# A decoder layer on one core: query norm powers in two parts, geometry behind the relational evictions, null shares on ScalarE

## The chip, the cores and the metric

The kernel runs on 1 core of one Trainium2 chip, as one launch. The metric is device time in microseconds (us) from one execution of the program; the kernel before was run three times, and its median counts. One more execution was taken with the hardware profiler, and all times of instructions are from that one.

Five engines work side by side, each through its own queue in order: TensorE (PE in the profile; PEld is its weight load), VectorE (DVE), ScalarE (ACT), GpSimd (POOL) and SyncE (SP), which here only issues DMAs. They wait for each other by semaphores. TensorE writes into PSUM, which has 8 banks of 2 KB a partition; VectorE and ScalarE read it out ("evict" it).

## The reference

Eight sequences of 256 tokens and 256 features pass one decoder layer with three parts, each followed by a residual add and a layer norm:

- Self attention, 16 heads of 64 with one shared key and value head: queries from the layer-normed input, queries and keys scaled to unit length, two learned null keys and null values ahead of the 256 own ones, a causal mask with a free prefix of 64, softmax, output product.
- Cross attention to a context of 256 tokens, 16 heads: `softmax(log(clip(g, 1e-6)) + q k / 8)`, where `g = relu(emb Wg + bg)` is a bias by head and pair of tokens, computed from four box coordinates: sines and cosines of `100 log(clip(|dx / w|, 1e-3))`, likewise for y, and of the logarithms of the ratios of widths and heights.
- A feed-forward part of 8 binary trees of depth 7 with 255 nodes each: a token follows a path by the signs of its logits, and only the nodes on the path give `silu(logit) * W_out`.

## The kernel before

**Stages.** After a set-up of some 45 us the kernel goes through 8 batches (one sequence each, `body(b, last)` on every engine), then through the trees for all tokens. In a batch, 16 pairs of heads are worked through: pairs 0 to 7 of the self attention, then the relational part with its 8 units, then pairs 0 to 7 of the cross attention (8 to 15 in the semaphores' counts). The last batch prepares no next one.

**Steps of an attention.** A loop over 11 steps `s` runs on each engine, as a software pipeline written out by hand. In self attention, step `s` holds: on TensorE the scores of pair `s`, one projection of the context (keys in steps 0 to 3, values in 4 to 6), the output products `first_out`, the transposes of the probabilities of pair `s-2`, the values of pair `s-3`; on VectorE the maxima of pair `s` and the biases made of them and the query norms, the reciprocal of the sums of pair `s-1`, half of the eviction of the transposed probabilities (`take_probs`), the eviction `o_t`, and a piece of the geometry of the distances; on ScalarE the exponentials of pair `s`, the evictions of the projections and the other half of `take_probs`; on GpSimd the multiplication of the exponentials by the reciprocals (`share`, a small one for the two nulls, `pn`, and a large one, `ee`, for each half of the tokens). The transposes of a pair write into one bank per head (`psT`), so those of pair `i` wait until both halves of pair `i-1` were taken. Scores of pair `p` wait for the exponentials of pair `p-2`, whose banks they use.

**Geometry.** The distances between boxes become sine and cosine features (`feat`, four parts). For the next batch: `geometry(b)` on VectorE (centres, widths, floors: seven small instructions) then ScalarE's absolute values, VectorE's floors, ScalarE's logarithms; and in the self attention of the next batch VectorE's `scaled(n)` (a fused multiply and subtract over 1024 columns) and `whole_turns(n, half)` (rounding and subtracting), then ScalarE's sines. `geometry` also frees the box buffer for the next load on SyncE's queue.

**Relational part.** A unit `n` is 4 bf16 products of 75 rows (`separable`) and 16 float32 products of 64 rows (`distances`) into two PSUM banks; `constant_first` says which group comes first. VectorE evicts both banks into `g` (L916). Between the units stand the null shares' transpose (`PNT`), the product of them with the null values, the transposes of x1 (`X1T`), and two query projections. VectorE's queue here: evictions of unit 0, the copy of the transposed null shares (L951), unit 1, the add of the first output to the input, its statistics, `geometry`, the normalisation of x1, units 2 to 5, the bias add, the next input's statistics, unit 6, the next input's normalisation, unit 7.

**Where two batches meet.** At the end of a batch `query_norms` gives 32 sums a partition (2 token tiles x 16 heads). GpSimd's `query_power` raises them to -0.5 in one instruction (L1472), then comes the power of the last layer norm. VectorE takes the maxima of pair 0 of the next batch, adds the second output, makes the statistics, and then the biases of pair 0, which wait for the query powers. Heads are placed so that the first four columns of a token tile hold pairs 0 and 4 (`place_of`).

**Ring of banks.** `USES` lists, in TensorE's order, who evicts a use of a bank ("a" ScalarE, "v" VectorE) and the bank (0 to 3 `psS`, 4 one half of `psO`, 5 and 6 `psT`). `use(b, u)` lets TensorE wait for the eviction of the bank's previous use in the ring; the counts `taken` and `through` follow from the list.

Of the kernel before, what the change touches and what calls it, by code (L numbers as in the profile page):

```python
# [16 lines left out]
ALU = mybir.AluOpType  # L17
# [5 lines left out]
S = 256  # L23
D = 256
KD = D // P
NT = S // P
# [33 lines left out]
def decoder(nc, a):  # L60

    with ExitStack() as ctx:
# [102 lines left out]
        def own(lo, n):  # L165
# [46 lines left out]
        SPARE, TRANSPOSED = 4, (5, 6)  # L212
        USES = ([("a", 5), ("a", 6)] + [("a", SPARE)] * 5
                + [("v", 0), ("v", 1)] + [("v", 2)] + [("v", 5), ("v", 6)] + [("v", SPARE)]
                + [("v", 2), ("v", 3)] + [("v", 0), ("v", 1)] + [("v", 5), ("v", 6)]
                + [("a", SPARE)] + [("v", 2), ("v", 3)] + [("a", SPARE)] + [("v", 0), ("v", 1)]
                + [("a", SPARE)] + [("v", 5), ("v", 6)] + [("a", SPARE), ("a", 5)]
# [5 lines left out]
        REL = (7, 10, 13, 15, 17, 20, 23, 26)  # L223
        PNT, OUT1, X1T = 9, 12, 19
        XQ = (22, 25, 28, 29)
# [20 lines left out]
        def bank_of(u):  # L246
            if BANK[u] in TRANSPOSED:
                return psT[:, TRANSPOSED.index(BANK[u]), :]
            return psS[:, BANK[u], :] if BANK[u] < SPARE else psO[:, 1, :]
# [99 lines left out]
        def _(pe):  # L349
# [94 lines left out]
            def body(b, last):  # L444
# [136 lines left out]
                pe.wait_ge(s_ring_v, taken(b, PNT))  # L581
# [15 lines left out]
                relational(5, True)  # L597
                if b == 0:
                    pe.wait_ge(s_w2, 16 * LOADS_W2)
                pe.wait_ge(s_ring_a, taken(b, X1T))  # L600
                project(b, XQ[0], xwq, 0, xc_t)
                relational(6, True)
# [170 lines left out]
        def _(dve):  # L773
# [29 lines left out]
            LN1_POW, LN0_POW, KEY_POW, QUERY_POW, LN2_POW = 1, 2, 3, 4, 5  # L803

            def powers(b, which):
                return which - 1 if isinstance(b, int) and b < 0 else 3 + 5 * b + which
# [88 lines left out]
            def biases(b, p):  # L895
                if p == 0:
                    dve.wait_ge(s_rstd, powers(b - 1, QUERY_POW))
# [4 lines left out]
            def body(b, last):  # L902
# [17 lines left out]
                for s in range(STEPS):  # L920
# [12 lines left out]
                    if s in (1, 4, 7):  # L933
                        scaled(b - 1, s // 3, then)
                    if s in (2, 5, 8):
                        whole_turns(b - 1, s // 3, 0, then)
                    if s in (3, 6, 8):
                        whole_turns(b - 1, min(s // 3 - 1, 1) if s < 8 else 2, 1, then)
                    if s == CH + 1:
                        scaled(b - 1, 3, then)  # L940
                        whole_turns(b - 1, 3, 0, then)
                    if s == CH + 2:
# [7 lines left out]
                o = bank(b, PNT)  # L950
                nc.vector.tensor_copy(pn_t[:, :, :].rearrange("p t s -> p (t s)"), o[0:H * NULLS, 0:S]).then_inc(s_ring_v, 1)  # L951
                for half in range(2):
                    relational(1, half)
                o = bank(b, OUT1)
# [672 lines left out]
```

## Time and profile before

| | |
|---|---|
| three runs | 1184.95, 1184.13, 1183.73 us; median 1184.13 |
| the profiled execution | 1184.41 us, its span 1182.6 us, mean granted TensorE clock 0.991 |
| busy in the span | PE 1118.9 us (95%), PEld 779.1, VectorE 841.8 (71%), ScalarE 648.0, GpSimd 348.4 |
| one batch, from one query power to the next | 375.2 to 486.7 us, 111.5 us; PE busy 108.3 of it, VectorE 91.6, ScalarE 73.0, GpSimd 42.9 |
| the chain that ended last, by engine | PE 69%, DVE 12%, POOL 9%, issue 5%, ACT 3%, DMA 1% |

The busy shares come from the page, the batch from a view that sums busy time in a stretch. A row of a timeline gives the start from the span's beginning, the length, the engine, the line of the kernel, the operation, what is written and read with the shape, how many instructions were merged, and in brackets how long the engine was idle before and what released it. Matmul ends are modelled; their starts are not. The chain of waits is followed back from the last instruction to what released it.

### The profile page before, as it was taken

The page shows a single profiled execution, that of the slowest core. Times are in us where ns is not written, and L with a number is a line of the kernel's source. Part 1 is how long each engine was busy: PE and PEld are TensorE (multiplying, and loading weights), DVE is VectorE, ACT ScalarE, POOL GpSimd, SP SyncE. Part 2 cuts the span into 40 slices and gives each one's busy share as a digit, 9 for nine tenths or more (in the row PEclk, how much of TensorE's full clock was granted, in tenths as well). Part 3 has the DMA queues.
Part 4 walks back from the last instruction along what each step waited for, and adds up shares of the span by engine and source line. Part 5 has one row for each costly group of instructions (what it writes and reads, how often), then busy time and mean ns, then how long its engine had stood idle before and what let it go on. Part 6 is the DMA issues. An engine that isn't in the chain of part 4 may idle for free.

```text
span 1182.6 us, 19491 instructions
## 1 busy us (share of the span) xinstructions
PE 1118.9 (95%) x7089; PEld 779.1 (66%) x7105; DVE 841.8 (71%) x1980; ACT 648.0 (55%) x1546; POOL 348.4 (29%) x435
## 2 busy tenths in 40 slices
PE   4799999999999999999999999999998899999997
PEld 3467766676767676767766776767675566666665
DVE  5988788878886889688878878887878333434343
ACT  5864774668386747664685668476736212121211
POOL 0431453245134504541553235234514100000000
PEclk9899999999999999999999999999999899999999
DMA  7211100100010001000100100010021000000000
GB/s 279 71 27 33 27 1 10 40 10 2 10 40 10 1 10 50 1 2 12 48 1 2 50 10 1 10 31 1 1 80 70 1 1 0 18 1 18 1 18 18
DMA packets 14648, 30.04 MB, mean 25 GB/s; under 512 B 4762, under 2 KB 8346, under 8 KB 12954
## 3 DMA queue, kind: packets, MB, share of 16 engines
q1 hardware_dynamic: 14554, 28.80, 8.0%
q8 instruction: 57, 0.93, 0.3%
q14 instruction: 37, 0.30, 0.1%
HBM read 25.03 MB, written 3.77 MB: 24 GB/s over the span
## 4 chain that ended last, share of the span: by engine, by line
PE 69%; DVE 12%; POOL 9%; issue 5%; ACT 3%; DMA 1%; SPq 0%; another core or an unknown queue 0%; POOLq 0%; DVEq 0%; ACTq 0%
PE psO L365 9%; PE psO L516 9%; PE psT L498 8%; PE psS L724 8%; PE psO L749 7%; PE psO L532 6%; PE psS L620 5%; POOL q_r L1472 4%; POOL ee L1495 4%; PE psO L525 4%; PE psS L437 2%; PE psS L467 2%; POOL pn L1495 2%; DVE g L916 2%; DVE ee L994 2%
## 5 line engine op out<-in xcount | busy, mean ns | idle before, releaser
L1495 POOL TENSOR_TENSOR ee<-ee,rec 128x512 f32<-128x512 f32 (+1 forms) x256 | 236.2, 933 | 192.3 <-DVE rec L998 192.3
L498 PE MATMUL psT<-ident,ee 128*128 128x128 f32 x896 | 121.4, 276 | 22.1 <-POOL ee L1495 17.3
L498 PEld LDWEIGHTS psT<-ident,ee 128*128 128x128 f32 x896 | 102.0, 141 | 60.4 <-POOL ee L1495 35.1
L1313 ACT ACTIVATE ee<-psS,sbias,q_r 128x130 f32<-128x130 f32 (+1 forms) x256 | 129.3, 526 | 20.7 <-DVE sbias L898 20.6
L1451 ACT ACTIVATE g<-psS,inb 128x512 f32<-128x512 f32 x64 | 44.0, 689 | 169.2 <-DVE g L1165 157.8
L516 PE MATMUL psO<-pt,v 128*64 128x256 f32 (+1 forms) x1024 | 125.1, 365 | 0.0
L910 DVE COPY pt<-psT 128x512 f32<-128x512 f32 (+1 forms) x128 | 78.6, 614 | 61.0 <-PE psT L498 60.0
L724 PE MATMUL psS<-g,w_a 128*128 128x512 f32 x256 | 118.0, 605 | 0.9 <-ACT g L1441 0.9
L749 PE MATMUL psO<-w_b,g 128*128 128x256 f32 x512 | 115.6, 379 | 0.0
L994 DVE CUSTOM_DVE_ANT_0 ee<-ee,g 128x256 f32<-128x256 f32 x256 | 106.0, 468 | 6.0 <-ACT ee L1353 6.0
L749 PEld LDWEIGHTS psO<-w_b,g 128*128 128x128 f32 x512 | 97.3, 190 | 16.1
L1353 ACT ACTIVATE ee<-psS,nmx 128x256 f32<-128x256 f32 x256 | 100.9, 488 | 12.7 <-DVE nmx L985 12.7
L1165 DVE TENSOR_SCALAR g<-psS,inb 128x512 bf16<-128x512 f32 x32 | 24.0, 750 | 107.5 <-PE psS L724 107.5
L985 DVE TENSOR_REDUCE nmx<-psS 128x4 f32<-128x1024 f32 x64 | 78.2, 1221 | 24.7 <-PE psS L620 23.7
L516 PEld LDWEIGHTS psO<-pt,v 128*64 128x64 f32 x1024 | 62.1, 136 | 41.5 <-issue 22.6
L724 PEld LDWEIGHTS psS<-g,w_a 128*128 128x128 f32 x256 | 49.4, 194 | 50.2 <-issue 48.7
L1495 POOL TENSOR_TENSOR pn<-ee,rec 128x4 f32<-128x4 f32 x128 | 42.4, 331 | 124.2 <-DVE rec L925 124.2
L1273 ACT ACTIVATE pt<-psT 128x512 f32<-128x512 f32 (+1 forms) x128 | 72.0, 562 | 12.5 <-PE psT L498 12.5
L1472 POOL TENSOR_TENSOR g<-g,mhalf 128x4 f32<-128x4 f32 x4 | 4.0, 1006 | 242.6 <-DVE g L1196 242.6
L1179 DVE SCALAR_TENSOR_TENSOR g<-psT,inb,g 128x512 f32<-128x512 f32 x64 | 45.1, 746 | 40.9 <-PE psT L736 21.3
L620 PE MATMUL psS<-kx,q_t 64*128 64x256 f32 x512 | 71.8, 399 | 0.0
L1472 POOL TENSOR_TENSOR q_r<-q_mx,mhalf 128x32 f32<-128x32 f32 x8 | 50.9, 6356 | 70.4 <-DVE q_mx L879 70.4
(179 smaller groups left out, 2130.1 us busy)
## 6 DMA issues: line engine op xcount, KB each, us to landing
w_b<-lr_d SPq DMA_DIRECT2D x24, 192.0 KB
inb<-in_x SPq DMA_DIRECT2D x8, 256.0 KB, 2.6
inb<-in_x_t SPq DMA_DIRECT2D x8, 256.0 KB, 2.7
inb<-in_box_i SPq DMA_DIRECT2D x8, 256.0 KB, 3.5
inb<-in_ctx_t SPq DMA_DIRECT2D x8, 256.0 KB, 2.7
w_a<-in_w_in SPq DMA_DIRECT2D x1, 2048.0 KB, 8.7
w_b<-in_w SPq DMA_DIRECT2D x1, 2048.0 KB, 8.0
out<-g SPq DMA_DIRECT2D x16, 128.0 KB, 1.8
```

The lines of the kernel that those rows point to most:

```text
L365: mm = nc.tensor.matmul(o[:, cc * S:(cc + 1) * S], w[:, k, c * P:(c + 1) * P], src[:, k, :], start=(k == 0), stop=(k == KD - 1))
L498: mm = nc.tensor.transpose(psT[:, hh, lo:lo + P], src, ident[:, :])
L516: mm = nc.tensor.matmul(o, lhs, rhs, start=(j == 0), stop=(j == NT - 1))
L620: mm = nc.tensor.matmul(psS[:, 2 * (i % 2) + hh, t * S:(t + 1) * S], q_t[rows, p, t * P:(t + 1) * P], kx[rows, p, :], start=True, stop=True)
L724: mm = nc.tensor.matmul(psS[:, 2 * (u % 2) + c, :], w_in[:, k, w * P:(w + 1) * P], x_cols[n % 2][:, k, :], start=(k == 0), stop=(k == KD - 1))
L749: mm = nc.tensor.matmul(o, m_t[u % 2][:, c, t * P:(t + 1) * P], w_2[:, 2 * tree + c, :], start=first, stop=final)
L910: nc.vector.tensor_copy(pt[:, i % 2, 1, 0:n], psT[:, 1, 0:n]).then_inc(s_ptv, 1)
L994: steps.append(nc.vector.tensor_tensor_reduce(e, e, g[:, t, 2 * (s - 1) + hh, :], 1.0, 0.0, ALU.mult, ALU.add, psum_e[:, i, 2 * t + hh:2 * ...
L1313: nc.scalar.activation(ee[:, s % 3, t, hh, 0:n], psS[:, 2 * (s % 2) + hh, lo:lo + n], ACT.Exp, bias=sbias[:, s, j:j + 1], scale=q_r[:, t, ...
L1353: nc.scalar.activation(ee[:, i % 3, t, hh, NULLS:NULLS + S], psS[:, 2 * (i % 2) + hh, t * S:(t + 1) * S], ACT.Exp, bias=nmx[:, i, 2 * t + ...
L1472: return nc.gpsimd.tensor_tensor(dst, src, mhalf[0:rows, 0:n], ALU.pow)
L1495: return nc.gpsimd.tensor_tensor(dst, ee[:, i % 3, t, :, lo:lo + n], rec[:, i, 2 * t:2 * t + 2].unsqueeze(2).broadcast_to([P, 2, n]), ALU. ...
```

## The change

- `query_power` issues two powers instead of one: over the first 4 heads' columns of both token tiles (8 columns in all), then over the other 12 (24 columns); each counts once on `s_rstd`. The biases of pair 0 wait for the first, those of pair 1 for the second.
- On VectorE the biases of pair 0 of the next batch stand right behind their maxima, ahead of the add of the second output and its statistics.
- The scale of part 2 of the distances goes from step 7 to step 8, ahead of both its turns. The other pieces keep their steps (the code lists them one by one).
- `geometry` goes from between the statistics and the normalisation of x1 to behind the evictions of unit 5. The first eviction of unit 2 stands in its old place in all batches.
- The transposed null shares are evicted by ScalarE between the sines of parts 2 and 3, and TensorE waits for that.
- TensorE's order of unit 6 and the first query projection is exchanged, and unit 6 has its distance products first. The second query projection goes to the other half of `psO` (`VALUES`), which the attention's values use before and after.
- The add of the first output waits for VectorE's normalisation of the batch before.

```diff
-        SPARE, TRANSPOSED = 4, (5, 6)
+        SPARE, TRANSPOSED, VALUES = 4, (5, 6), 7
-                + [("v", 0), ("v", 1)] + [("v", 2)] + [("v", 5), ("v", 6)] + [("v", SPARE)]
+                + [("v", 0), ("v", 1)] + [("a", 2)] + [("v", 5), ("v", 6)] + [("v", SPARE)]
-                + [("a", SPARE)] + [("v", 2), ("v", 3)] + [("a", SPARE)] + [("v", 0), ("v", 1)]
-                + [("a", SPARE)] + [("v", 5), ("v", 6)] + [("a", SPARE), ("a", 5)]
+                + [("a", SPARE)] + [("v", 2), ("v", 3)] + [("v", 0), ("v", 1)] + [("a", SPARE)]
+                + [("a", VALUES)] + [("v", 5), ("v", 6)] + [("a", SPARE), ("a", 5)]
-        REL = (7, 10, 13, 15, 17, 20, 23, 26)
+        REL = (7, 10, 13, 15, 17, 20, 22, 26)
-        XQ = (22, 25, 28, 29)
+        XQ = (24, 25, 28, 29)
...
# TensorE
-                pe.wait_ge(s_ring_v, taken(b, PNT))
+                pe.wait_ge(s_ring_a, taken(b, PNT))
...
                 relational(5, True)
+                relational(6, False)
                 if b == 0:
                     pe.wait_ge(s_w2, 16 * LOADS_W2)
                 pe.wait_ge(s_ring_a, taken(b, X1T))
                 project(b, XQ[0], xwq, 0, xc_t)
-                relational(6, True)
                 project(b, XQ[1], xwq, 1, xc_t)
                 relational(7, True)
...
# VectorE
-            LN1_POW, LN0_POW, KEY_POW, QUERY_POW, LN2_POW = 1, 2, 3, 4, 5
+            LN1_POW, LN0_POW, KEY_POW, QUERY_POW, LN2_POW = 1, 2, 3, 4, 6
...
-                if p == 0:
-                    dve.wait_ge(s_rstd, powers(b - 1, QUERY_POW))
+                if p < 2:
+                    dve.wait_ge(s_rstd, powers(b - 1, QUERY_POW) + p)
...
-                    if s in (1, 4, 7):
-                        scaled(b - 1, s // 3, then)
...
+                    if s == 8:
+                        scaled(b - 1, 2, then)
+                        whole_turns(b - 1, 2, 0, then)
+                        whole_turns(b - 1, 2, 1, then)
...
-                o = bank(b, PNT)
-                nc.vector.tensor_copy(pn_t[:, :, :].rearrange("p t s -> p (t s)"), o[0:H * NULLS, 0:S]).then_inc(s_ring_v, 1)
                 for half in range(2):
                     relational(1, half)
                 o = bank(b, OUT1)
+                if b >= 1:
+                    dve.wait_ge(s_seq, b + 1)
...
                 statistics(x1, then)
-                if last:
-                    relational(2, 0)
-                else:
-                    geometry(b, then)
+                relational(2, 0)
                 dve.wait_ge(s_rstd, powers(b, LN1_POW))
                 normalise([x1[:, t, :] for t in range(NT)], x1).then_inc(s_x1, 1)
-                if not last:
-                    relational(2, 0)
                 relational(2, 1)
                 for n in (3, 4, 5):
                     for half in range(2):
                         relational(n, half)
+                    if not last and n == 5:
+                        geometry(b, then)
...
                     largest(b + 1, 0, then)
+                    biases(b + 1, 0)
...
-                else:
-                    biases(b + 1, 0)
...
# ScalarE
                     if s == CH + 2:
                         sine(2)
-                        sine(3)
+                o = bank(b, PNT)
+                nc.scalar.activation(pn_t[:, :, :].rearrange("p t s -> p (t s)"), o[0:H * NULLS, 0:S],
+                                     ACT.Copy).then_inc(s_ring_a, 1)
+                sine(3)
...
# GpSimd
-                inverse_root(q_r[:, :, :].rearrange("p t h -> p (t h)"), q_mx[:, :]).then_inc(s_rstd, 1)
+                norms = q_mx[:, :].rearrange("p (t h) -> p t h", t=NT)
+                for lo, hi in ((0, 4), (4, H)):
+                    nc.gpsimd.tensor_tensor(q_r[:, :, lo:hi], norms[:, :, lo:hi],
+                                            mhalf[:, 0:NT * (hi - lo)].rearrange("p (t h) -> p t h", t=NT),
+                                            ALU.pow).then_inc(s_rstd, 1)
```

## Rows read from the trace of the kernel before

**Rows 1.** Timeline of TensorE, steps 8 and 9: start us, length us, instruction, [idle before].
```profile
409.25 1.99 PE L532 MATMUL psO<-w_a,o_t 128*128 128x256 f32 x8
412.21 0.88 PE L498 MATMUL psT<-ident,ee 128*128 128x128 f32 x6 [0.97 <-POOL ee L1495]
...
413.82 1.99 PE L532 MATMUL psO<-w_a,o_t 128*128 128x256 f32 x8
415.65 0.82 PE L498 MATMUL psT<-ident,ee 128*128 128x128 f32 x6
```

**Rows 2.** Timeline of TensorE, where a batch begins.
```profile
381.65 1.95 PE L365 MATMUL psT<-inb,xwk 128*128 128x256 f32 x8
383.94 0.93 PE L437 MATMUL psS<-kb,q_t 64*128 64x130 f32 x8 [0.35 <-ACT ee L1313]
...
385.03 1.95 PE L365 MATMUL psO<-inb,xwk 128*128 128x256 f32 x8
387.21 0.88 PE L498 MATMUL psT<-ident,ee 128*128 128x128 f32 x6 [0.23 <-POOL ee L1495]
```

**Rows 3.** Timeline of TensorE, relational units 2 to 5.
```profile
425.64 0.61 PE L456 MATMUL psS<-w_b,lr_c 75*128 75x256 bf16 x4
...
428.62 0.60 PE L456 MATMUL psT<-w_b,lr_c 75*128 75x256 bf16 x4
...
430.24 0.66 PE L594 MATMUL psO<-ident,x 128*128 128x128 f32 x4
431.44 0.60 PE L456 MATMUL psS<-w_b,lr_c 75*128 75x256 bf16 x4 [0.55 <-DVE g L916]
...
433.06 1.99 PE L365 MATMUL psO<-xc_t,xwq 128*128 128x256 f32 x8
```

**Rows 4.** Timeline of TensorE, the same place in the last batch.
```profile
876.27 0.66 PE L594 MATMUL psO<-ident,x 128*128 128x128 f32 x4
876.76 0.60 PE L456 MATMUL psS<-w_b,lr_c 75*128 75x256 bf16 x4
```

**Rows 5.** The page's costliest groups, GpSimd's powers: busy us, mean ns, then idle.
```profile
L1472 POOL TENSOR_TENSOR g<-g,mhalf 128x4 f32<-128x4 f32 x4 | 4.0, 1006 | 242.6 <-DVE g L1196 242.6
...
L1472 POOL TENSOR_TENSOR q_r<-q_mx,mhalf 128x32 f32<-128x32 f32 x8 | 50.9, 6356 | 70.4 <-DVE q_mx L879 70.4
```

**Rows 6.** Timeline of all engines, where a batch begins.
```profile
375.05 2.41 DVE L825 TENSOR_TENSOR feat<-feat,v_i 128x1024 f32<-128x1024 f32 x2
375.22 6.34 POOL L1472 TENSOR_TENSOR q_r<-q_mx,mhalf 128x32 f32<-128x32 f32 x1 [8.62 <-DVE q_mx L879]
...
379.00 0.69 DVE L1020 TENSOR_TENSOR x<-x,psO 128x512 f32<-128x512 f32 x1 [0.60 <-PE psO L532]
379.54 1.28 ACT L1313 ACT_TABLE_LOAD   x1
...
381.79 0.46 ACT L1313 ACTIVATE ee<-psS,sbias,q_r 128x130 f32<-128x130 f32 x1 [0.96 <-DVE sbias L898]
...
382.91 0.16 DVE L898 TENSOR_TENSOR sbias<-nmx,q_r 128x4 f32<-128x4 f32 x1
```

**Rows 7.** Timeline of all engines, step 7 of the self attention.
```profile
409.22 0.20 POOL L1495 TENSOR_TENSOR pn<-ee,rec 128x4 f32<-128x4 f32 x1 [2.31 <-DVE rec L925]
...
409.95 1.22 POOL L1495 TENSOR_TENSOR pn<-ee,rec 128x4 f32<-128x4 f32 x1
...
411.08 0.49 ACT L1273 ACTIVATE pt<-psT 128x384 f32<-128x384 f32 x1
411.13 1.03 POOL L1495 TENSOR_TENSOR ee<-ee,rec 128x512 f32<-128x512 f32 x1
```

**Rows 8.** Timeline of VectorE, relational part.
```profile
427.68 0.42 DVE L812 TENSOR_TENSOR c_i<-inb 128x256 f32<-128x256 f32 x1
...
429.37 0.73 DVE L794 TENSOR_SCALAR x<-x,ln_m,ln_r 128x256 f32<-128x256 f32 x2
...
440.09 1.29 DVE L916 TENSOR_SCALAR g<-psT 128x512 f32<-128x512 f32 x2 [1.44 <-PE psT L467]
```

More of the change, by code:

```diff
@@ L248, in bank_of @@
                 return psT[:, TRANSPOSED.index(BANK[u]), :]
+            if BANK[u] == VALUES:
+                return psO[:, 0, :]
             return psS[:, BANK[u], :] if BANK[u] < SPARE else psO[:, 1, :]
@@ L800, in bank @@
                 return bank_of(u)
-            LN1_POW, LN0_POW, KEY_POW, QUERY_POW, LN2_POW = 1, 2, 3, 4, 5
+            LN1_POW, LN0_POW, KEY_POW, QUERY_POW, LN2_POW = 1, 2, 3, 4, 6
             def powers(b, which):
-                return which - 1 if isinstance(b, int) and b < 0 else 3 + 5 * b + which
+                return which - 1 if isinstance(b, int) and b < 0 else 4 + 6 * b + which
             def geometry(b, then):
@@ L932, in body @@
                         log_widths(b - 1, then)
-                    if s in (1, 4, 7):
-                        scaled(b - 1, s // 3, then)
[L935 to L939, printed above, removed]
+                    if s == 1:
+                        scaled(b - 1, 0, then)
+                    if s == 2:
+                        whole_turns(b - 1, 0, 0, then)
+                    if s == 3:
+                        whole_turns(b - 1, 0, 1, then)
+                    if s == 4:
+                        scaled(b - 1, 1, then)
+                    if s == 5:
+                        whole_turns(b - 1, 1, 0, then)
+                    if s == 6:
+                        whole_turns(b - 1, 1, 1, then)
+                    if s == 8:
+                        scaled(b - 1, 2, then)
+                        whole_turns(b - 1, 2, 0, then)
+                        whole_turns(b - 1, 2, 1, then)
+                    if s == 9:
                         scaled(b - 1, 3, then)
                         whole_turns(b - 1, 3, 0, then)
-                    if s == CH + 2:
+                    if s == 10:
                         whole_turns(b - 1, 3, 1, then)
```

## The prediction

> **What bounds the kernel now.** I read the page's busy table and its 40 slices first: the matmul engine is busy nearly throughout the eight batches at a granted clock of full speed, and from about 930 us on, the tree stage runs on it alone, which no edit touches. So time can only come from places where TensorE waits. I then read the matmul engine's timeline over one batch (375 to 487 us; batches 1 to 6 repeat it), looking at the idle time in brackets and at how far apart the starts of like groups lie, since matmul ends are modelled. Eight 256-column matmuls that wait for nothing take 1.83 us to the next group's start (413.82 to 415.65) [rows 1]. Measured against that, four waits of this batch meet the change:
>
> - Two where a batch begins. The key projection at 381.65 takes 2.29 us to the next start, since the third pair's scores wait for ScalarE's exponentials of pair 0; the one at 385.03 takes 2.18, since the first transposes wait for GpSimd's shares [rows 2]. Excess 0.46 + 0.35 = 0.81 us.
> - One in step 8 of the self attention. The output products at 409.25 take 2.96 us to the transposes of pair 6, named as waiting for GpSimd [rows 1]: excess 1.13 us.
> - One in the relational part. From the transposes of x1 (430.24) to unit 5 (431.44) it is 1.20 us, with "DVE g" as releaser [rows 3]. In the last batch, which has no geometry, the same four transposes take 876.27 to 876.76, 0.49 [rows 4]: excess 0.71 us.
>
> Other waits (in the cross attention and in its last step) hang on chains that begin inside those steps; the change issues nothing there, so they stay.
>
> **The query powers in two parts.** The one power of 32 columns takes 6.36 us, one of 4 columns 1.01 [rows 5]. A line through both gives 0.19 us a column, so 8 columns cost 1.8 and 24 columns 4.8, 6.6 for the pair. Neither form stands in the trace: the first part lies between 1.0 and 6.4, the second between 1.0 and 6.4 as well; I take the line, since the rows lie far apart in columns and the time between them grows nearly as they do. The power starts at 375.22 [rows 6], so the first part is done at 377.0 and the second at 381.9. VectorE's bias of pair 0 now stands before the add of the second output instead of behind its statistics; VectorE idles 0.60 us ahead of that add (379.00) [rows 6], so the 0.16 us of the bias has a cover, and without it the add is 0.16 later, with nothing urgent behind it. What is late next is ScalarE: its logarithms run to 379.5, then it loads a table of 1.28 us, which ends at 380.82; only then can the first exponential start, which now starts at 381.79 after waiting 0.96 for the bias [rows 6]. So the exponentials gain 0.96. The scores need 0.46 of that; the reciprocal, which stands behind the bias of pair 1 (382.91 and 0.16 long [rows 6]), can follow it at once, so GpSimd's shares come some 0.8 earlier, which covers the other 0.35 as well. The bias of pair 1 waits for the second part, done 1 us before it: no wait added. The layer norm's power behind the pair on GpSimd is 0.3 later and not needed before step 10. Gain 0.81 at each of the 7 boundaries: 5.7 us.
>
> Here a rule speaks against the edit. The two float32 maxima operations of VectorE with two SBUF inputs that run from 375.05 to 377.46 lie beside the power and take 2.41 us for two, their usual length [rows 6], so the power does not keep VectorE off. The Trainium skill (SBUF — State Buffer, section "SBUF: two separate sides") says that a GpSimd operation that reads SBUF and a VectorE operation with two SBUF inputs exclude each other, the first to start holding the shared ports for its whole length; by that the bias, which reads two SBUF tiles, would wait out the second part. The trace doesn't bear it out for this power; what it would do is the third rival.
>
> **The moved scale.** In step 7 the 1.27 us scale of part 2 on VectorE starts at 409.84, before GpSimd's second small share; that share then takes 1.22 us instead of 0.20, and the large one (1.03) starts at 411.13 [rows 7]: it is VectorE's scale that holds it. With the scale in step 8 the large share ends about 1.02 earlier, at 411.14, and TensorE itself would be ready at 409.25 + 1.83 = 411.08. But the transposes of pair 6 overwrite the bank from which ScalarE copies the probabilities of pair 5, and that copy runs from 411.08 to 411.57 [rows 7]; it follows the exponentials of pair 7, which nothing here moves. So the wait shrinks from 412.21 to about 411.62: gain 0.59 of the 1.13, in all 8 batches, 4.7 us. Bounds: 0 if step 8 becomes late, 1.13 if the copy were no bound. Step 8 on VectorE then holds the scale and both turns; it had waited for those transposes anyway, and its next customer, the values of pair 7, comes after two more output products, a relational unit and another product, so I cost it at nothing; without that cover the 1.27 us would come back.
>
> **Geometry, null shares, relational units.** The seven geometry instructions run on VectorE from 427.68 to 429.37 [rows 8], 1.69 us, between the statistics of x1 and its normalisation. Behind the evictions of unit 5 they no longer delay those of unit 2, whose banks unit 5 needs. The null shares' copy (0.3 us of VectorE) goes to ScalarE, between two sines where it has nothing to do. So the 0.71 us wait goes in the 7 batches with geometry: 5.0 us. The new wait in VectorE's queue, for its own normalisation of the batch before, is for work several instructions back in its own order, and costs nothing. Nothing on SyncE's queue is passed: the box loads that geometry releases stand behind loads that wait for unit 7.
>
> Two adjacent units: 425.64 to 428.62 is 2.98 us for a pair that keeps its row form, 431.44 to 433.06 is 1.62 for one alone [rows 3]; 3.24 - 2.98 = 0.26. The two query projections behind them now follow a bf16 product and each other; they lose the slow first matmul that one pays behind a distance product, together about 0.16 (1.83 against 8 starts 0.216 apart; bounds 0 and 0.2). With 0.42 in each of 8 batches: 3.4 us. The second projection gets a bank of its own, so it does not wait for the eviction of the first.
>
> What is late next in this stretch is VectorE. Its work between the add of the first output and unit 7 is the same 1.69 us of geometry, in another place, while TensorE arrives 0.71 + 0.42 = 1.13 earlier. Before its eviction of unit 7 it idles 1.44 us for TensorE (440.09) [rows 8]; 0.31 is left, so it stays just off the path.
>
> **Sum.** 5.7 + 4.7 + 5.0 + 3.4 = 18.8 us. The profiled execution took 1184.41 us (its span 1182.6 and 1.8 around it), 0.28 above the median of the three runs, 1184.13; 1184.4 - 18.8 = 1165.6, against the median 1165.3. I predict 1165.5 us.
>
> **Rivals.**
> First, VectorE takes over in the relational part: 0.31 us is little, and if geometry beside other evictions, or the bias add and statistics before unit 6, end later than I reckon, the score products of pair 0 wait for unit 6's eviction. For it: the thin rest. Against it: all these instructions are in the trace with steady durations. At worst it takes back the 1.13 in 7 batches, 7.9 us: 1173.5; half of it is 1169.5.
> Second, the boundary gives nothing, because the first part takes so long, or ScalarE starts its exponentials no earlier: 1165.6 + 5.7 = 1171.3. The same size, 4.7, goes if step 8 is late: 1170.3.
> Third, VectorE's bias waits for GpSimd's second part (381.9). Then the add and its statistics, which take some 2 us from 379.00 on [rows 6], stand behind it instead of before it, the bias of pair 1 moves from 382.91 to about 385.1, the reciprocal behind it from 383.9 to 385.3, and each boundary costs 1.4 instead of gaining 0.81: 7 x 2.2 = 15.5, 1181.1. This is the port rule's time. Against it: the unhindered operations beside the power.
> Fourth, on the other side: a power costs by the call or by its strided rows and not by its columns, so each part takes 6.36 [rows 5]. The pair ends at 387.9, the bias of pair 1 and the reciprocal behind it come 4.2 late, and 7 x (4.2 + 0.81) = 35 gives 1200. It decides from a pair of about 10.5 us on (a reciprocal 1.9 late, 13 us over 7 boundaries, which is what the other edits give). Against it: 1.01 for 4 columns.
>
> **How the numbers follow.** Forecast 0.60, its own range 1162 to 1169; first rival 0.14, second 0.13, third 0.05, fourth 0.05; 0.03 for no effect at all, the waits coming back elsewhere. The range reaches from 1161.5 (the full 1.13 of the scale) to 1173, the first rival nearly whole. A difference of 0.2%, 2.4 us, is about what a measurement of this kernel tells from none. Faster by more: forecast, first and second rivals and most of the third, 0.91; slower 0.05 to 0.06; the rest the same.
>
> **What would show it.** In the profile of the changed kernel: two GpSimd powers of about 1.8 and 4.8 us, the first exponential right behind the table load; the small share of pair 6 at 0.2 us and the transposes of pair 6 released by ScalarE's copy with about 0.5 us of idle left; no idle ahead of unit 5, and 2.98 us for units 5 and 6; the batch period 2.5 us shorter than 111.5. I am wrong if VectorE names itself ahead of the first cross scores, if the powers sum to over 8 us, or if the wait at the transposes of pair 6 is as long as before.

## The result and the profile after

The changed kernel takes 1165.52 us in the median of four runs (1165.13 to 1165.81) against 1184.16 before (the three runs above and one of 1184.20); the ratio is 0.9842, with a 95% interval of 0.9825 to 0.9859. That is 18.6 us less; 1165.5 was forecast. The profiled execution took 1165.13 us, its span 1163.3.

The page, as a whole: busy times, and the chain that ended last, by engine.

```profile
PE 1112.9 (96%) x7105; PEld 780.5 (67%) x7105; DVE 838.6 (72%) x1972; ACT 650.5 (56%) x1554; POOL 343.1 (29%) x443
...
PE 86%; issue 5%; DVE 5%; POOL 2%; ACT 2%; DMA 0%; SPq 0%; POOLq 0%; DVEq 0%
```

TensorE was 1118.9 us busy in a span of 1182.6 and is now 1112.9 busy in 1163.3. Of the 6.0 us less, 5.1 lie in the two groups whose order was changed: the query projections (47.9 to 44.9 us in all batches) and the distance products into `psS` (44.3 to 42.2). In the chain its share went from 69% to 86%, and GpSimd's from 9% to 2%: the chain no longer runs through the query powers. In batches 1 to 6 one query power starts 108.93 us after the other, where it was 111.51: 2.58 us a batch.

TensorE's timeline, where a batch begins and at step 8 of the self attention (answers to [rows 1, 2]).

```profile
374.94 1.95 PE L367 MATMUL psT<-inb,xwk 128*128 128x256 f32 x8
376.81 0.93 PE L439 MATMUL psS<-kb,q_t 64*128 64x130 f32 x8
...
377.91 1.95 PE L367 MATMUL psO<-inb,xwk 128*128 128x256 f32 x8
379.69 0.82 PE L500 MATMUL psT<-ident,ee 128*128 128x128 f32 x6
...
401.68 1.99 PE L534 MATMUL psO<-w_a,o_t 128*128 128x256 f32 x8
404.07 0.85 PE L500 MATMUL psT<-ident,ee 128*128 128x128 f32 x6 [0.40 <-issue]
```

At the batch's beginning the key projections take 1.87 (374.94 to 376.81) and 1.78 us to the next start, where they took 2.29 and 2.18: both waits are gone. At step 8 it is 2.39 us (401.68 to 404.07) where it was 2.96, and a wait of about half a microsecond stays, as the prediction has it.

The same engine in the relational part (answer to [rows 3]): transposes of x1, units 5 and 6, two query projections, and behind unit 7 the first cross scores and the projection that follows them.

```profile
422.01 0.66 PE L596 MATMUL psO<-ident,x 128*128 128x128 f32 x4
422.50 0.60 PE L458 MATMUL psS<-w_b,lr_c 75*128 75x256 bf16 x4
423.03 2.06 PE L469 MATMUL psS<-kron,feat 64*128 64x128 f32 x32
425.02 0.61 PE L458 MATMUL psS<-w_b,lr_c 75*128 75x256 bf16 x4
425.46 3.62 PE L367 MATMUL psO<-xc_t,xwq 128*128 128x256 f32 x16
428.92 0.60 PE L458 MATMUL psT<-w_b,lr_c 75*128 75x256 bf16 x4
...
430.50 1.14 PE L622 MATMUL psS<-kx,q_t 64*128 64x256 f32 x8
431.56 1.99 PE L367 MATMUL psO<-xc_t,xwq 128*128 128x256 f32 x8
```

The end of the same stretch in the kernel before:

```profile
439.88 1.03 PE L620 MATMUL psS<-kx,q_t 64*128 64x256 f32 x8
440.84 1.99 PE L365 MATMUL psO<-xc_t,xwq 128*128 128x256 f32 x8
```

Transposes to unit 5: 0.49 us instead of 1.20. Units 5 and 6 run their 32 distance products in one piece (2.06), and from unit 5 to the projections it is 2.96; the two projections are merged into one row of 3.62. From unit 5 to the first cross scores it is 8.00 us; before, from 431.44 on, it was 8.44. These scores themselves now take 1.06 us to the next start, where they took 0.96, so to the projection behind them it is 9.06 instead of 9.40.

All engines where the batch begins (answer to [rows 6]); the two powers are merged into one row of 6.67. Below it stand the instructions of the query powers, by length in ns (min/median/max) and form.

```profile
368.34 2.36 DVE L827 TENSOR_TENSOR feat<-feat,v_i 128x1024 f32<-128x1024 f32 x2
368.51 6.67 POOL L1503 TENSOR_TENSOR q_r<-q_mx,mhalf 128x8 f32<-128x8 f32 x2 [8.62 <-DVE q_mx L881]
...
371.67 0.16 DVE L900 TENSOR_TENSOR sbias<-nmx,q_r 128x4 f32<-128x4 f32 x1
...
372.22 0.69 DVE L1030 TENSOR_TENSOR x<-x,psO 128x512 f32<-128x512 f32 x1 [0.38 <-PE psO L534]
372.82 1.28 ACT L1321 ACT_TABLE_LOAD   x1
...
374.12 0.46 ACT L1321 ACTIVATE ee<-psS,sbias,q_r 128x130 f32<-128x130 f32 x1
```

```profile
L1503 POOL TENSOR_TENSOR q_r<-q_mx,mhalf x2: 2547/3353/4159, 368.5 to 371.0; 128x8 f32<-128x8 f32 x1, 128x24 f32<-128x24 f32 x1
```

The first exponential (374.12) now comes right behind the table load that starts at 372.82, with no idle in brackets, where it waited 0.96 us. The bias of pair 0 (371.67) is out ahead of the add (372.22), which now waits only 0.38 for TensorE. The two powers take 2.55 and 4.16 us, not 1.8 and 4.8.

Step 7, GpSimd and ScalarE (answer to [rows 7]).

```profile
402.35 0.20 POOL L1510 TENSOR_TENSOR pn<-ee,rec 128x4 f32<-128x4 f32 x1
...
402.50 1.04 POOL L1510 TENSOR_TENSOR ee<-ee,rec 128x512 f32<-128x512 f32 x1
...
403.48 0.49 ACT L1281 ACTIVATE pt<-psT 128x384 f32<-128x384 f32 x1
```

The second small share is 0.20 long instead of 1.22, and the large one ends at 403.54. TensorE's transposes start at 404.07, right behind ScalarE's copy (403.48 and 0.49 long).

VectorE in the relational part (answer to [rows 8]).

```profile
420.35 0.74 DVE L796 TENSOR_SCALAR x<-x,ln_m,ln_r 128x256 f32<-128x256 f32 x2 [0.22 <-POOL ln_r L1483]
...
424.24 1.29 DVE L918 TENSOR_SCALAR g<-psS 128x512 f32<-128x512 f32 x2 [0.17 <-PE psS L469]
425.45 0.42 DVE L814 TENSOR_TENSOR c_i<-inb 128x256 f32<-128x256 f32 x1
...
429.07 1.28 DVE L918 TENSOR_SCALAR g<-psS 128x512 f32<-128x512 f32 x2
...
430.91 1.28 DVE L918 TENSOR_SCALAR g<-psT 128x512 f32<-128x512 f32 x2
```

Geometry starts at 425.45, behind unit 5. The eviction of unit 7 (430.91) has no idle ahead of it any more, where it had 1.44 us. The evictions of unit 6 (429.07) end at 430.35, and the first cross scores, which use unit 6's banks, start at 430.50: here VectorE has come onto the path, though TensorE's row of 430.50 names no wait.

### The profile page after: what moved, and what is told of

The parts are those of the page before. It is cut to its first block, busy times and chain, and to the rows that moved or that the text cites. A ratio compares the mean times of both kernels' runs of the same rounds, so it can differ in the third digit from the quotient of the medians.

```text
span 1163.3 us, 19522 instructions
## 1 busy us (share of the span) xinstructions
PE 1112.9 (96%) x7105; PEld 780.5 (67%) x7105; DVE 838.6 (72%) x1972; ACT 650.5 (56%) x1554; POOL 343.1 (29%) x443
## 4 chain that ended last, share of the span: by engine, by line
PE 86%; issue 5%; DVE 5%; POOL 2%; ACT 2%; DMA 0%; SPq 0%; POOLq 0%; DVEq 0%
PE psO L534 10%; PE psO L367 10%; PE psO L518 10%; PE psT L500 8%; PE psS L726 8%; PE psO L751 7%; PE psS L622 5%; PE psS L439 5%; PE psO L527 4%; PE psS L469 3%; PE psT L367 3%; PE psT L469 2%; PE psS L458 2%; POOL ee L1510 2%; PE psS L443 2%
## 5 line engine op out<-in xcount | busy, mean ns | idle before, releaser
L1503 POOL TENSOR_TENSOR q_r<-q_mx,mhalf 128x8 f32<-128x8 f32 (+1 forms) x16 | 54.2, 3403 | 70.4 <-DVE q_mx L881 70.4
L1483 POOL TENSOR_TENSOR ln_r<-ln_v,mhalf 128x2 f32<-128x2 f32 x24 | 16.7, 694 | 186.6 <-DVE ln_v L792 186.6
```

## The experiments

All medians below are of four runs; the kernel before, run beside them, had medians of 1183.66 to 1183.94 us. The "period" is the time from the start of one batch's query power to the next one's, the same to 0.05 us in batches 1 to 6 of a profile; it is free of what happens in set-up and trees. The medians below stray by up to about a microsecond from what the periods give.

```
kernel                                     median us   period us   against the changed one
before                                     1184.16     111.51      +2.58
changed                                    1165.52     108.93
one power, bias in its old place           1171.65     109.75      +0.82
scale in step 7                            1169.67     109.49      +0.56
geometry ahead of the normalisation        1168.84     109.46      +0.53
units 5 and 6 apart                        1167.84     109.27      +0.34
null shares on VectorE                     1167.47     109.27      +0.34
three powers                               1164.73     108.92      -0.01
copy ahead of the exponentials             1161.43     108.48      -0.45
  the same, scale in step 7                1169.88     109.50      +0.57
one power, bias early                      1176.66     110.58      +1.65
floors behind the bias                     1179.26     111.04      +2.11
both copies ahead                          1156.07     107.77      -1.16
```

The theory was that of the prediction: four waits of TensorE, each worth what it measured. The rivals were that one wait had taken the place of another, above all with VectorE as the new bound of the relational part.

**One power, bias in its old place.**

```diff
-                for lo, hi in ((0, 4), (4, H)):
-                    nc.gpsimd.tensor_tensor(q_r[:, :, lo:hi], norms[:, :, lo:hi], ...
+                inverse_root(q_r[:, :, :].rearrange("p t h -> p (t h)"), q_mx[:, :]).then_inc(s_rstd, 1)
...
                     largest(b + 1, 0, then)
-                    biases(b + 1, 0)
...
+                else:
+                    biases(b + 1, 0)
```

> The changed kernel with the query norms' power in one instruction again and the biases of pair 0 back behind the statistics; all else stays. Theory (the two parts let the exponentials of a batch start right behind ScalarE's table load, 0.81 us a boundary, 7 boundaries): 1165.5 + 5.7 = 1171.2 us, the first exponential again waits about 1 us for its bias and TensorE stands about 0.4 us at the scores of pair 2 and 0.35 at the first transposes of a batch. Rival (the gain of a batch's beginning came from elsewhere, or a later wait takes it up anyway): 1165.5 to 1167.

Measured: 1171.65 us, ratio to before 0.9896 (0.9881 to 0.9911). TensorE's timeline of this kernel, at a batch's beginning:

```profile
377.69 1.95 PE L367 MATMUL psT<-inb,xwk 128*128 128x256 f32 x8
379.97 0.93 PE L439 MATMUL psS<-kb,q_t 64*128 64x130 f32 x8 [0.33 <-ACT ee L1322]
...
381.06 1.95 PE L367 MATMUL psO<-inb,xwk 128*128 128x256 f32 x8
383.24 0.88 PE L500 MATMUL psT<-ident,ee 128*128 128x128 f32 x6 [0.23 <-POOL ee L1507]
```

Both old waits are back, 2.28 and 2.18 us to the next start, named for ScalarE's exponentials and for GpSimd's shares, and the period is 0.82 us longer, against 0.81 forecast. The gain of the boundary is this edit's alone.

**Scale in step 7.**

```diff
-                    if s == 8:
+                    if s == 7:
                         scaled(b - 1, 2, then)
+                    if s == 8:
                         whole_turns(b - 1, 2, 0, then)
```

> The changed kernel with the scale of part 2 back in step 7 of the self attention; all else stays. Theory (VectorE's scale holds GpSimd's second small share; ScalarE's copy is the next bound, so 0.58 us a batch): 1165.5 + 4.7 = 1170.2 us, the small share of pair 6 takes 1.2 us again, and the output products take 2.96 us to the transposes of pair 6 instead of 2.39. Rival (the whole 1.1 us was gained and the remaining wait belongs to something that the move itself made late): 1174. Second rival (it moves nothing): 1165.5.

Measured: 1169.67 us, 0.9877 (0.9862 to 0.9891). The small share of pair 6 on GpSimd, and TensorE's row behind it:

```profile
403.15 1.22 POOL L1511 TENSOR_TENSOR pn<-ee,rec 128x4 f32<-128x4 f32 x1
```

```profile
402.51 1.99 PE L534 MATMUL psO<-w_a,o_t 128*128 128x256 f32 x8
405.42 0.88 PE L500 MATMUL psT<-ident,ee 128*128 128x128 f32 x6 [0.92 <-POOL ee L1511]
```

The share takes 1.22 us again and the output products 2.91 to the transposes; the period grows by 0.56, against 0.59 forecast. The full 1.1 us is excluded.

**Geometry ahead of the normalisation.**

```diff
-                relational(2, 0)
+                if last:
+                    relational(2, 0)
+                else:
+                    geometry(b, then)
...
+                if not last:
+                    relational(2, 0)
                 relational(2, 1)
...
-                    if not last and n == 5:
-                        geometry(b, then)
```

> The changed kernel with geometry back between the statistics and the normalisation of x1; all else stays. Theory (unit 5 then waits 0.7 us for the eviction of unit 2 in 7 batches, less at most 0.1 that VectorE costs at unit 6 now): 1165.5 + 4.5 = 1170 us, with VectorE idle again ahead of the eviction of unit 7. Rival (VectorE bounds the relational part either way, so the wait only changes its place): 1165.5 to 1167.

Measured: 1168.84 us, 0.9873 (0.9858 to 0.9888). TensorE's transposes of x1 and unit 5, then VectorE's eviction of unit 7:

```profile
423.10 0.66 PE L596 MATMUL psO<-ident,x 128*128 128x128 f32 x4
424.31 0.60 PE L458 MATMUL psS<-w_b,lr_c 75*128 75x256 bf16 x4 [0.55 <-DVE g L918]
```

```profile
432.46 1.29 DVE L918 TENSOR_SCALAR g<-psT 128x512 f32<-128x512 f32 x2 [0.96 <-PE psT L469]
```

The wait at unit 5 is back in full, 1.21 us from start to start, but the period grows by 0.53 only: VectorE, which now has 0.96 us of idle ahead of unit 7, had cost the changed kernel some of the gain. TensorE's rows show how much: the projection behind the first cross scores,

```profile
433.21 1.13 PE L367 MATMUL psO<-xc_t,xwq 128*128 128x256 f32 x4
```

starts 8.90 us behind unit 5, against 9.06 in the changed kernel, so VectorE costs that kernel 0.16 us a batch. Both theory and rival have a part in it: most of the wait is gone for good, and about a quarter of it changed place.

**Units 5 and 6 apart.**

```diff
-                relational(6, False)
...
                 project(b, XQ[0], xwq, 0, xc_t)
+                relational(6, True)
```

with the first projection's place and the second one's bank in the ring as before.

> The changed kernel with unit 6 back behind the first query projection, its bf16 products first, and the second projection back in the bank of the first; all else stays. Theory (adjacent units save the change of row form, 0.44 us a batch of TensorE's own time): 1165.5 + 3.5 = 1169.0 us; unit 5 to the first cross scores takes 8.44 us again instead of 8.00. Rival (VectorE bounds that stretch, so TensorE's saving goes into its wait): 1165.5 to 1166.5.

Measured: 1167.84 us, 0.9865 (0.9849 to 0.9882). TensorE needs 8.44 us from unit 5 to the first cross scores again, 0.44 more, and 9.40 to the projection behind them, 0.34 more than in the changed kernel; the period grows by 0.34. With VectorE out of the way this stretch takes 8.90 (geometry ahead of the normalisation), so TensorE saves 0.50 of its own, of which 0.16 goes to VectorE's lateness.

**Null shares on VectorE.**

```diff
+                o = bank(b, PNT)
+                nc.vector.tensor_copy(pn_t[:, :, :].rearrange("p t s -> p (t s)"), o[0:H * NULLS, 0:S]).then_inc(s_ring_v, 1)
                 for half in range(2):
                     relational(1, half)
...
-                nc.scalar.activation(pn_t[:, :, :].rearrange("p t s -> p (t s)"), o[0:H * NULLS, 0:S],
-                                     ACT.Copy).then_inc(s_ring_a, 1)
```

> The changed kernel with the null shares' copy back on VectorE, behind unit 0; all else stays. Theory A (VectorE is on the path of the relational part now: it idles no more ahead of unit 7): its 0.33 us more, less the two small idles of 0.2 us that it still has there, delay the first cross scores by 0.1 to 0.3 us in a batch: 1166.5 to 1168 us. Rival (VectorE is still off the path and the move was free): 1165.5.

Measured: 1167.47 us, 0.9865 (0.985 to 0.988), in theory A's range, but not at its place. TensorE's last output product of the self attention and the null shares' product, here and then in the changed kernel:

```profile
415.96 1.13 PE L534 MATMUL psO<-w_a,o_t 128*128 128x256 f32 x4
417.35 1.12 PE L585 MATMUL psO<-vw,pn_t 32*128 32x256 f32 x4 [0.26 <-DVE pn_t L963]
```

```profile
415.29 1.13 PE L534 MATMUL psO<-w_a,o_t 128*128 128x256 f32 x4
416.35 1.13 PE L585 MATMUL psO<-vw,pn_t 32*128 32x256 f32 x4
```

Here the null product waits for VectorE's copy, 1.39 us from start to start instead of 1.06. The loss is at the null product and not at the first cross scores. In the kernel before that product was hardly late (423.46 to 424.58, 1.12 us); TensorE now comes 0.57 us earlier to this stretch, by the moved scale, and VectorE does not keep up with it. That the scale is the reason is read from these rows; no run tests it.

**Three powers.**

```diff
-                for lo, hi in ((0, 4), (4, H)):
+                for lo, hi in ((0, 4), (4, 8), (8, H)):
```

> The changed kernel with the query powers in three parts of 8, 8 and 16 columns, waited for by pairs 0, 1 and 2. The two parts of 8 and 24 columns took 2.55 and 4.16 us, against 1.8 and 4.8 forecast. Theory (0.16 us a column, as between 2 columns, 0.69, and 4 columns, 1.01, and the first part alone waits about 0.9 us at its start, for VectorE's floor operation that began 0.17 us before it): 2.55, 1.65 and 2.9 us. Rival (a strided part costs a fixed 1.75 and 0.1 a column, the line through 2.55 and 4.16): 2.55, 2.55 and 3.36. The time stays at 1165.5 with both, since the exponentials wait for the table load and not for the powers.

Measured: 1164.73 us, 0.9842 (0.9825 to 0.9858); the period is as in the changed kernel. The powers of one batch, lengths min/median/max:

```profile
L1503 POOL TENSOR_TENSOR q_r<-q_mx,mhalf x3: 1634/2551/2897, 367.9 to 372.0; 128x8 f32<-128x8 f32 x2, 128x16 f32<-128x16 f32 x1
```

In order they are 2.55 (8 columns), 1.63 (8 columns) and 2.90 (16 columns): the theory's 2.55, 1.65 and 2.9. The strided parts have no price of their own, and the first part alone is 0.91 longer than its columns.

**Floors behind the bias.**

```diff
-                    distance_floor(b, 2)
-                    distance_floor(b, 3)
                     largest(b + 1, 0, then)
                     biases(b + 1, 0)
+                    distance_floor(b, 2)
+                    distance_floor(b, 3)
```

> The changed kernel with VectorE's last two floor operations (two SBUF inputs, 1.2 us each) behind the maxima and biases of the next batch's pair 0 instead of beside the start of the query powers; the maxima and the bias read PSUM and small tiles. Theory (the first power waits at its start for the floor operation that began just before it): the first part takes 1.65 us instead of 2.55 and the second, unless a floor operation begins just ahead of it, 4.2. Rival (the 0.9 us belong to a first power after a long idle): 2.55 as before. The time grows with both, since the logarithms of two parts come some 2 us later, ahead of ScalarE's table load: 7 boundaries by about 1.5 us, 1176.

Measured: 1179.26 us, 0.9959 (0.9945 to 0.9974); more than expected, since the first scores of pair 2 now wait 1.60 us for exponentials that come later still. The powers, and VectorE's two floors, which now begin in the middle of the second power (374.83 to 378.99):

```profile
L1503 POOL TENSOR_TENSOR q_r<-q_mx,mhalf x2: 1636/2899/4162, 373.2 to 374.8; 128x8 f32<-128x8 f32 x1, 128x24 f32<-128x24 f32 x1
```

```profile
376.27 2.35 DVE L827 TENSOR_TENSOR feat<-feat,v_i 128x1024 f32<-128x1024 f32 x2
```

The first part is 1.64 us: the 0.91 us belong to the floor operation that began 0.17 us before the power, and not to a first power after a long idle. The floors that begin beside a running power take 2.35 for two, their usual length, and the power its usual 4.16.

The set-up of the changed kernel shows the same wait at two other lags. Operations of VectorE with two SBUF inputs, 1.2 us each, start there 0.04 us ahead of the power of 8 columns (32.63 against 32.67) and 0.43 ahead of the one of 24 (34.91 against 35.34). The powers take 2.69 and 4.81 us, 1.05 and 0.65 longer than 1.64 and 4.16. Lag and surplus add up to 1.09 and 1.08 us, and at the beginning of a batch to 0.17 + 0.91 = 1.08: the power waits for what is left of VectorE's operation.

**One power, bias early.**

```diff
-                for lo, hi in ((0, 4), (4, H)):
-                    nc.gpsimd.tensor_tensor(q_r[:, :, lo:hi], norms[:, :, lo:hi], ...
+                inverse_root(q_r[:, :, :].rearrange("p t h -> p (t h)"), q_mx[:, :]).then_inc(s_rstd, 1)
...
-                if p < 2:
-                    dve.wait_ge(s_rstd, powers(b - 1, QUERY_POW) + p)
+                if p == 0:
+                    dve.wait_ge(s_rstd, powers(b - 1, QUERY_POW))
```

> The changed kernel with the query powers in one instruction again, but the biases of pair 0 left ahead of the add of the second output; all else stays. Theory (what the split buys is that a bias put early in VectorE's queue does not hold the add and the statistics behind it): the bias waits to the end of the power of 6.3 us, the add and the statistics (2.0 us) then stand behind it, the reciprocal of pair 0 comes about 1.9 us later than in the changed kernel, and 7 boundaries cost 12 to 13 us: 1177 to 1179. Rival (only the exponentials' start counts, as with the bias in its old place): 1171.7.

Measured: 1176.66 us, 0.9939 (0.9924 to 0.9954), just under the range expected. All engines, the bias and the add behind it:

```profile
377.95 0.16 DVE L900 TENSOR_TENSOR sbias<-nmx,q_r 128x4 f32<-128x4 f32 x1 [3.25 <-POOL q_r L1483]
378.03 0.68 DVE L1030 TENSOR_TENSOR x<-x,psO 128x512 f32<-128x512 f32 x1
```

The bias waits 3.25 us for the whole power, and the add (378.03) and the statistics stand behind it. The period is 1.65 longer than with two powers and 0.83 longer than with one power and the bias in its old place: the early bias alone is a loss, and the split is what makes it a gain. The split alone, with the bias in its old place, was not run. A row of the kernel before lets one estimate it:

```profile
381.59 0.16 DVE L898 TENSOR_TENSOR sbias<-nmx,q_r 128x4 f32<-128x4 f32 x1 [0.56 <-POOL q_r L1472]
```

The bias in its old place waits 0.56 us for the power, so the split alone could start the exponentials by about that much earlier, and only the rest of the 0.96 needs the new place.

**Copy ahead of the exponentials**, and **the same with the scale in step 7.**

```diff
+                    if s == CH - 1:
+                        take_probs(s - 2, 3 * P)
                     if s < CH:
                         act.wait_ge(s_bias, b * NPAIR + s + 1)
...
-                    if 2 <= s < CH + 2:
+                    if 2 <= s < CH + 2 and s != CH - 1:
                         take_probs(s - 2, 3 * P)
```

> The changed kernel with one more exchange: in step 7 ScalarE copies the probabilities of pair 5 ahead of the exponentials of pair 7 instead of behind them. Theory (that copy is what bounds the transposes of pair 6 now): the wait of 0.56 us there goes, nearly whole, in 8 batches: 1165.5 - 4.2 = 1161.3 us. Rival (GpSimd's shares bound them at the same time): 1165.5.

> As the kernel with the copy ahead of the exponentials, but with the scale of part 2 back in step 7. Theory (two bounds, the share held by the scale and the copy behind the exponentials, and the later one decides): the copy alone gains nothing while the scale holds the share: 1170.2 us, as with the scale back and the copy in its place. Rival (the copy was the only bound): 1161.3.

Measured: 1161.43 us, 0.9816 (0.9801 to 0.9831), and with the scale in step 7 1169.88 us, 0.9886 (0.9871 to 0.9901). TensorE's output products and transposes of pair 6 with the copy first:

```profile
401.18 1.99 PE L534 MATMUL psO<-w_a,o_t 128*128 128x256 f32 x8
403.09 0.88 PE L500 MATMUL psT<-ident,ee 128*128 128x128 f32 x6
```

They lie 1.91 us apart, against 2.39 in the changed kernel and 1.83 for products that wait for nothing; the rest is GpSimd's large share, which ends at 403.04. With the scale in step 7 the period is 109.50 us, as it is without the copy's move (109.49). So there were two bounds, one behind the other: the share, 1.1 us late, then the copy, 0.5 late. The copy's move is worth nothing before the scale's, which fits that the trace of before names GpSimd alone.

**Both copies ahead.** In addition, in step 8 of the cross attention:

```diff
+                    if s == CH:
+                        take_probs(CH + s - 2, 4 * P)
                     if not last and s == CH:
                         act.wait_ge(s_rec, b * NPAIR + CH + 4)
                         queries(b, 3)
                         keys_t(b)
-                    if 2 <= s < CH + 2:
+                    if 2 <= s < CH + 2 and s != CH:
                         take_probs(CH + s - 2, 4 * P)
```

> The kernel with ScalarE's copy of pair 5 ahead of the exponentials of pair 7, and in addition, in step 8 of the cross attention, ScalarE's copy of the probabilities of pair 14 ahead of the evictions of the last queries and of the transposed keys. Theory (TensorE's wait of 0.69 us at the transposes of pair 15 is for that copy, which stands behind three evictions): 7 batches by 0.6 us, 1161.4 - 4.2 = 1157.2 us. Rival (the query norms come later by the copy's 0.6 us and take it back where the batches meet): 1161.4.

Measured: 1156.07 us, 0.9766 (0.975 to 0.9782). The output products of the cross attention and the transposes of pair 15, on TensorE:

```profile
466.23 1.99 PE L534 MATMUL psO<-xwo,o_t 128*128 128x256 f32 x8
468.06 1.04 PE L500 MATMUL psT<-ident,ee 128*128 128x128 f32 x8
```

They lie 1.83 us apart where it was 2.52 (in the changed kernel 470.25 to 472.77). There ScalarE's copy came behind three evictions and ended at 472.68, just ahead of the transposes:

```profile
472.06 0.62 ACT L1281 ACTIVATE pt<-psT 128x512 f32<-128x512 f32 x1
```

So the wait that the trace only called "issue" was for that copy. The period falls by 0.71 us with the second copy's move, all of the 0.69 that was waited, so the move costs nothing where the batches meet. This version beats both kernels.

## Why the prediction was right, and where it was not

The time and the four main mechanisms came out as forecast, but not every step.

- The batch boundary: 0.81 us forecast, 0.82 by undoing it. Its reason holds too: ScalarE's table load is what the first exponential now follows. The price of the parts was off: 1.8 and 4.8 us by a line through 4 and 32 columns, 2.55 and 4.16 measured. The step that failed is the line: the 32-column power contains 0.91 us of waiting at its start, which the 4-column power does not have. [rows 6] hold the reason, a floor operation that starts 0.17 us ahead of the power; they were read only for what the power does to VectorE, and not the other way round. Without this wait the powers cost 0.158 us a column (8 columns 1.64, 16 columns 2.90, 24 columns 4.16). The wrong prices had no effect, because the first part still ended before the bias could be reached, 371.06 against 371.67.
- The moved scale: 0.59 forecast, 0.56 by undoing it. That ScalarE's copy would be the next bound is shown by the copy's own move, which takes nearly all that was left.
- Geometry and the adjacent units: 0.71 and 0.42 forecast, 0.53 and 0.34 by undoing them. What TensorE saves by itself was sized right or a little low: 1.20 to 0.49 us at unit 5, and 0.50 for the units and projections (9.40 to 8.90). Of the 0.42, the 0.16 for the two projections does not follow from its own figures, since 1.83 less 8 times 0.216 is 0.10 for each; the two measure 3.46 us (425.46 to 428.92) instead of twice 1.83, 0.20 less. The step that failed is "0.31 is left, so it stays just off the path". VectorE's idle time ahead of unit 7 went to nothing. The subtraction 1.44 - 1.13 left out that VectorE gets two waits of its own when it runs ahead: 0.22 us for GpSimd's power of the layer norm (420.35) and 0.17 for unit 5 on TensorE (424.24). That makes -0.08 instead of 0.31. The first rival was right in kind and took back 0.16 of its 1.13 us; it is one loss, which shows in both runs (0.50 - 0.34 where the units are undone, 0.71 - 0.53 where geometry is).
- The null shares: no term of their own in the sum, worth 0.34 by undoing them. The step that failed is that the move counted only as VectorE's time, and the wait of the null product behind the copy was put at nothing. With the copy on VectorE that product is 0.33 us late in the changed kernel (1.39 against 1.06), because TensorE comes there earlier.

The five undone edits add up to 0.82 + 0.56 + 0.53 + 0.34 + 0.34 = 2.59 us a batch, and the whole change is worth 2.58. Such a sum need not close, since each was undone with the others in place. The prediction's sum was 2.53 for a full batch: what it had too much at geometry and the units (0.26) it had too little at the null shares (0.34). That the two errors nearly cancel, and that the median meets the forecast within 0.02 us, is luck.

The third and the fourth rival are excluded: the bias ran beside the second power, and a power costs by its columns. The second is excluded by the 0.82 of the boundary and the 0.56 of the scale. By the Trainium skill (SBUF — State Buffer, section "SBUF: two separate sides"), whichever starts first of a GpSimd operation that reads SBUF and a VectorE operation with two SBUF inputs holds the ports that they share for its whole length. One half of that agrees with what was measured: a GpSimd power waits for a VectorE operation with two SBUF inputs that began before it (0.91 us). The other half, that VectorE would wait for the power, does not show: floors that begin beside it keep their length (2.35 us for two). For this power the measurement decides.

Not tried: what would take VectorE off the path in the relational part again.

## What to carry to other kernels

When a wait is to be removed, list everything that the waiting instruction waits for, with the time at which each comes: here the next semaphore came only 0.6 us ahead of the one that the trace named, so 0.6 of the 1.1 us could be had by the first move and no more. When two engines run a stretch almost abreast, every gain on one must be set against the other's queue, waits included that only arise once it runs ahead. An instruction in order that is moved forward holds what stands behind it: splitting what it waits for can turn the same move from a loss of 0.83 us into a gain of 0.82.

## What the runs showed of the hardware

The power of GpSimd costs 0.158 us a column of 128 partitions and some 0.37 besides (8, 16 and 24 columns: 1.64, 2.90, 4.16), whether the columns lie together or in two strided groups. It waits at its start for the rest of a VectorE operation with two SBUF inputs that runs already (1.05, 0.91 and 0.65 us behind operations of 1.2 that began 0.04, 0.17 and 0.43 us before it), and the profile counts this wait as busy time of the power, not as idle time ahead of it. Once begun it did not slow such an operation (two floors beside it took 2.35 us, as elsewhere).
